# Attention and mixture of experts on one core: the third unit's q and k multiplied like the first two, and a reordered end of the attention

### What is the reference?

```python
def layernorm(x):
    return (x - x.mean(-1)) / sqrt(x.var(-1) + 1e-5)

# x, ctx: [32, 64, 128]
h = layernorm(x)
q, k, v = heads(h @ W_Q), heads(ctx @ W_K), heads(ctx @ W_V)
q, k = xpos(q), xpos(k, downscale=True)   # a * cos_s + swap_pairs(a) * sin_s
sim = (q @ k.T) * decay_mask
ret = sim @ v
ret = (ret - ret.mean(-1)) / sqrt(ret.var(-1) + 1e-5)      # per head
gate = silu(h @ g_w.T + g_b)
x = x + (ret * gate) @ out_w.T + out_b

h = layernorm(x)
scores = softmax(h @ Wg + bg)
e = argmax(scores)
y = silu(h @ W1[e] + b1[e]) @ W2[e] + b2[e]
x = x + y * scores[e]
```

### What does the change do?

- The third unit's q and k and their swapped twins come from PE, as those of the first two. DVE multiplies both by the tables out of PSUM: q right behind the second unit's, k between the two halves of the first unit's mask. The DMA swap begins with the fourth unit. The product that centres the weights of gate and values moves behind the first scores; the values and gate of the second unit are projected into `bank_x` ahead of the first half of its products.
- The floors are the bias of ACT's square roots, one root for each tile in place of one for each part. The transposition of the floors, its copy and the products that added the floors are gone.
- The variances of the second part come behind the last unit's first products, and those of the third part behind its second products and one start of the projection; the rest of PE's closing list is put in another order.
- POOL's addition of the output bias and DVE's scaling of the last gate move to ACT and POOL. The second norm subtracts the mean and multiplies, so DVE's product of mean and inverse root is gone.

```diff
         attn = sb("attn", [P, TOKENS])
+        third_q_parts = attn[:, 0:2 * UNIT].rearrange("p (s n) -> p s n", s=2)
         rows = sb("rows", [P, TILES, 2 * D + EXPERTS])
...
         turn_banks = [bank_x, bank_y]
-        var_banks = [bank_x, bank_x, bank_y] + [score_banks[:, 0, :]] * 2
+        var_banks = [bank_x, bank_y, score_banks[:, 0, :], score_banks[:, 3, :], score_banks[:, 0, :]]
         x1_banks = [score_banks[:, 1 + r, 0:2 * WIDE] for r in range(3)] + [product_banks[:, r, 0:2 * WIDE] for r in range(2)]
...
                 b = m % SWAPS
-                sp.wait_ge(qk_copied, m - 1)
+                sp.wait_ge(qk_copied, m - 2)
                 for odd in range(2):
...
                 b = m % SWAPS
-                pool.wait_ge(swapped[b], 32 * ((m - 2) // SWAPS + 1))
+                pool.wait_ge(swapped[b], 32 * ((m - 3) // SWAPS + 1))
                 pool.wait_ge(k_summed, m)
...
             def add_k(m):
-                if m < 2:
+                if m < 3:
                     pool.wait_ge(k_rotated, m + 1)
                 else:
-                    pool.wait_ge(k_multiplied, m - 1)
+                    pool.wait_ge(k_multiplied, m - 2)
+                if m >= 2:
                     pool.wait_ge(scores_done, m - 1)
...
-
-            def add_out_bias(c):
-                pool.wait_ge(xT_in[c + 1], 16)
-                pool.wait_ge(out_bias_in, 16)
-                cols = slice(QUARTER * c, QUARTER * c + QUARTER)
-                pool.tensor_scalar(xT_plus_b[:, cols], xT[:, cols], out_bias[:, 0:1], None, ALU.add
-                                   ).then_inc(late_xb_done, 1)
...
                 for t in range(*PARTS[g]):
-                    last = pool.tensor_scalar(rows[:, t, 0:D], rows[:, t, D:2 * D], rstd2[:, t:t + 1], shift2[:, t:t + 1],
-                                              ALU.mult, ALU.add)
+                    last = pool.tensor_scalar(rows[:, t, 0:D], rows[:, t, D:2 * D], mean_var2[:, t, 0:1], rstd2[:, t:t + 1],
+                                              ALU.subtract, ALU.mult)
                 last.then_inc(xn2_done, 1)
...
             add_q(1)
+            add_q(2)
+            add_k(2)
             roots(0)
-            for m in range(UNITS - 2):
+            add_gate_bias(0)
+            for m in range(1, UNITS - 2):
                 add_q(m + 2)
...
             add_gate_bias(UNITS - 2)
-            square(0)
             add_gate_bias(UNITS - 1)
-            square(1)
-            square(2)
-            for g in range(4):
+            for g in range(3):
+                square(g)
+            for g in range(len(PARTS)):
                 scale_gate(g)
-                if g == 0:
-                    add_out_bias(3)
             for g in range(len(PARTS)):
...
             act.dma_start(cst[:, CENTRE_FROM:EARLY_CONSTS], consts[:, CENTRE_FROM:EARLY_CONSTS]).then_inc(causal_in, 16)
+            act.dma_start(out_bias[:, :], out_b).then_inc(out_bias_in, 16)
             act.wait_ge(warm_zeroed, 1)
...
             def head_roots(g):
-                first, end = PARTS[g]
-                act.wait_ge(hvar_done, max(g + 1, 2))
-                nc.scalar.activation(head_std[:, first:end, :],
-                                     var_banks[g][:, HEADS * first:HEADS * end].rearrange("p (t h) -> p t h", h=HEADS), ACT.Sqrt
-                                     ).then_inc(hstd_done, 1)
+                if g == 0:
+                    act.wait_ge(floors_done, 1)
+                act.wait_ge(hvar_done, g + 1)
+                for t in range(*PARTS[g]):
+                    last = nc.scalar.activation(head_std[:, t, :], var_banks[g][:, HEADS * t:HEADS * t + HEADS], ACT.Sqrt,
+                                                bias=head_eps[:, t:t + 1])
+                last.then_inc(hstd_done, 1)
...
             split_q(0, range(GH // 2))
+            add_out_bias(0)
+            add_out_bias(1)
             act.wait_ge(wgv_done, 1)
...
                                  ).then_inc(wgv_copied, 1)
-            split_q(1, range(GH // 2))
-            copy_qk(2)
-            split_q(1, range(GH // 2, GH - 1))
+            split_q(1, range(GH - 1))
             copy_values(0, bank_y)
...
             copy_qk(3)
-            for c in range(2):
-                add_out_bias(c)
+            split_q(2, range(GH // 2))
+            copy_values(1, bank_x)
+            even_heads(0)
             copy_gate(0, bank_y).then_inc(gv_copied, 1)
-            add_out_bias(2)
-            for m in range(1, UNITS - 1):
+            copy_gate(1, bank_x).then_inc(gv_copied, 1)
+            split_q(2, range(GH // 2, GH))
+            copy_qk(4)
+            close_gate(0)
+            for m in range(2, UNITS - 1):
                 split_q(m + 1, range(GH // 2))
...
                 close_gate(m - 1)
-            act.wait_ge(floors_turned, 1)
-            nc.scalar.activation(eps_rows[:, :], bank_x[0:TILES, 0:P], ACT.Copy).then_inc(floors_copied, 1)
             close_gate(UNITS - 2)
-            even_heads(UNITS - 2)
             close_gate(UNITS - 1)
             nc.scalar.activation(unused[:, 1:2], warm[:, 0:1], ACT.Sqrt)
+            even_heads(UNITS - 2)
             head_roots(0)
+            square_unit(UNITS - 2)
             head_roots(1)
-            square_unit(UNITS - 2)
+            even_heads(UNITS - 1)
             head_roots(2)
-            even_heads(UNITS - 1)
             square_unit(UNITS - 1)
+            add_out_bias(2)
+            head_roots(3)
+            head_roots(4)
+            add_out_bias(3)
             act.wait_ge(late_consts_in, 32)
             nc.scalar.activation(before_ones[:, 0, :], const("before"), ACT.Copy).then_inc(converted, 1)
-            head_roots(3)
-            head_roots(4)
             for u in range(5):
...
                 dve.wait_ge(k_summed, m)
-                rotate(k_parts, (bank_y, product_banks[:, 0, :])[m], rotary[1]).then_inc(k_rotated, 1)
+                rotate(k_parts, (bank_y, product_banks[:, 0, :], product_banks[:, 0, :])[m], rotary[1]).then_inc(k_rotated, 1)
...
             def rotate_q(m):
-                if m < 2:
+                if m < 3:
                     dve.wait_ge(q_done, m + 1)
-                dve.wait_ge(q_summed, m)
-                if m < 2:
-                    rotate(q_parts, (bank_x, product_banks[:, 1, :])[m], rotary[0]).then_inc(q_rotated, 1)
+                if m != 2:
+                    dve.wait_ge(q_summed, m)
+                if m < 3:
+                    into = third_q_parts if m == 2 else q_parts
+                    rotate(into, (bank_x, product_banks[:, 1, :], bank_x)[m], rotary[0]).then_inc(q_rotated, 1)
                 else:
-                    dve.wait_ge(swapped[m % SWAPS], 32 * ((m - 2) // SWAPS + 1))
+                    dve.wait_ge(swapped[m % SWAPS], 32 * ((m - 3) // SWAPS + 1))
                     nc.vector.tensor_tensor(q_parts[:, :, :].rearrange("p s (b i) -> p s b i", b=UB),
...
             rotate_q(1)
+            rotate_q(2)
             dve.wait_ge(causal_in, 16)
...
                 mask_scores(m, 0)
-                if m >= 1:
+                if m == 0:
+                    rotate_k(2)
+                else:
                     odd_heads(m - 1)
...
                     statistics(0, QT)
-                if m < UNITS - 2:
+                elif m < UNITS - 2:
                     rotate_q(m + 2)
...
-            def scale_last_gate():
-                first, end = PARTS[4]
-                dve.wait_ge(hrstd_done, 5)
-                dve.wait_ge(gate_done, UNITS)
-                nc.vector.tensor_tensor(gate_rstd[:, first:end, :].rearrange("p t (h d) -> p t h d", d=HD),
-                                        gate[:, first:end, :].rearrange("p t (h d) -> p t h d", d=HD),
-                                        head_rstd[:, first:end, :].unsqueeze(3).broadcast_to([P, end - first, HEADS, HD]),
-                                        ALU.mult).then_inc(last_gate_rstd_done, 1)
-
...
                 dve.wait_ge(std2_done, g + 1)
-                inverted = step(nc.vector.reciprocal(rstd2[:, tiles], std2[:, tiles]))
-                dve.wait_ge(dve_step, inverted)
-                nc.vector.scalar_tensor_tensor(out=shift2[:, tiles], in0=mean_var2[:, tiles, 0], scalar=-1.0,
-                                               in1=rstd2[:, tiles], op0=ALU.mult, op1=ALU.mult).then_inc(rstd2_done, 1)
+                nc.vector.reciprocal(rstd2[:, tiles], std2[:, tiles]).then_inc(rstd2_done, 1)
...
                 n = end - first
+                dve.wait_ge(rstd2_done, 3 if end == EARLY_ROUTED else len(PARTS))
                 tiles = slice(first, end)
...
             invert_heads(1)
+            odd_heads(UNITS - 1)
             invert_heads(2)
-            odd_heads(UNITS - 1)
             close_attention(0)
...
             invert_heads(4)
-            scale_last_gate()
             close_attention(2)
...
                 pe.wait_ge(ctx_in[PIECE_OF[m]], 16)
-                if m == 2:
```

(106 more changed lines are left out.)

### What did one profiled run look like?

One profiled execution on the slowest core, in us unless ns is written; L12 is line 12 of the kernel. 1 busy time (PEld: TensorE's weight loads), 2 busy tenths in 40 slices (PEclk: granted clock), 3 DMA queues, 4 the chain that ended last, 5 costly groups with the idle time before them and its releaser, 6 DMA issues.

```text
span 139.5 us, 4391 instructions
## 1 busy us (share of the span) xinstructions
PE 114.2 (82%) x1439; PEld 93.7 (67%) x1439; DVE 86.8 (62%) x260; ACT 70.5 (51%) x208; POOL 80.2 (57%) x101
## 2 busy tenths in 40 slices
PE   6989856999998689999801686699999999999820
PEld 2778443875785488999500232599999999999710
DVE  0097459888987564349989993346666566555310
ACT  2236857488897763223645000345666555666600
POOL 3062357977999967510793008777774665455550
PEclk9999998699999997799996558999999999999995
DMA  4993438411168992000089701433432111111110
GB/s 123 285 326 103 150 117 233 138 42 71 51 230 305 386 413 115 0 5 0 0 301 271 53 0 39 117 106 96 117 89 74 38 40 42 40 38 42 40 38 0
DMA packets 13317, 16.30 MB, mean 117 GB/s; under 512 B 3952, under 2 KB 9840, under 8 KB 13296
## 3 DMA queue, kind: packets, MB, share of 16 engines
q1 hardware_dynamic: 11440, 12.38, 28.3%
q0 software_dynamic: 1280, 3.22, 8.0%
q10 hardware_dynamic: 576, 0.43, 1.0%
HBM read 11.23 MB, written 3.22 MB: 104 GB/s over the span
## 4 chain that ended last, share of the span: by engine, by line
PE 47%; POOL 17%; issue 13%; DVE 11%; DMA 7%; ACT 1%; ACTq 0%; POOLq 0%; DVEq 0%
PE product_banks L1225 15%; PE score_banks L1217 7%; PE bank_y L1217 7%; DMA token_rows<-expert_weights 5%; POOL k_parts L327 5%; POOL rstd L359 3%; PE bank_y L954 3%; DVE stats L748 2%; POOL k_sum L338 2%; POOL gate L350 2%; DMA got_rows<-token_rows,indices 2%; PE score_banks L1079 2%; POOL got_rows L418 2%; POOL q_sum L344 2%; PE product_banks L1029 2%
## 5 line engine op out<-in xcount | busy, mean ns | idle before, releaser
L1225 PE MATMUL product_banks<-w_all,squares 128*128 x184 | 24.8, 278 | 0.7 <-ACT squares L610 0.7
L610 ACT ACTIVATE squares<-bank_y,b_all 128x128 f32<-128x128 f32 x48 | 13.7, 368 | 22.2 <-PE bank_y L1217 22.2
L418 POOL DMA_INDIRECT got_rows<-token_rows,indices x16 | 16.8, 1052 | 13.9 <-DMA token_rows<-expert_weights 9.3
L423 POOL DMA_INDIRECT out<-got_rows,indices x16 | 16.5, 1032 | 13.5 <-DVE got_rows L925 13.5
L1225 PEld LDWEIGHTS product_banks<-w_all,squares 128*128 128x128 f32 x184 | 22.3, 191 | 1.0 <-issue 0.9
L680 DVE TENSOR_TENSOR sim<-score_banks,cst 128x1024 f32<-128x1024 f32 x16 | 19.4, 1217 | 3.0 <-PE score_banks L1010 3.0
L446 ACT ACTIVATE q_heads<-q_sum,cst 128x256 f32<-128x256 f32 x30 | 13.7, 503 | 8.0 <-POOL q_sum L344 8.0
L925 DVE SCALAR_TENSOR_TENSOR got_rows<-product_banks,got_rows 128x128 f32 x23 | 8.1, 351 | 15.4 <-PE product_banks L1225 15.4
L610 ACT ACTIVATE squares<-score_banks,b_all 128x128 f32<-128x128 f32 x44 | 12.6, 369 | 8.0 <-PE score_banks L1217 8.0
L1029 PE MATMUL product_banks<-sim,strips 64*32 64x128 f32 x512 | 11.5, 292 | 3.0 <-DVE retT L688 2.1
L954 PE MATMUL bank_y<-warm 128*128 128x512 bf16 x24 | 10.2, 591 | 4.1 <-DVE slot_parts L851 2.9
(11 more groups left out here) (175 smaller groups left out, 216.2 us busy)
## 6 DMA issues: line engine op xcount, KB each, us to landing
w_all<-in_w SPq DMA_DIRECT2D x8, 512.0 KB, 7.2
rows<-rows SPq DMA_DIRECT2D x12, 128.0 KB, 2.8
token_rows<-rows SPq DMA_DIRECT2D x3, 512.0 KB, 4.0
x_all<-in_x SPq DMA_DIRECT2D x4, 256.0 KB, 5.2
xT<-in_x_t SPq DMA_DIRECT2D x3, 256.0 KB, 5.1
ctxT<-in_ctx SPq DMA_DIRECT2D x3, 256.0 KB, 5.3
b_all<-in_b SPq DMA_DIRECT2D x1, 512.0 KB, 11.2
token_rows<-rows SPq DMA_DIRECT2D x2, 256.0 KB, 4.5
```

The costliest lines, as they stand in the source:

```text
L418: pool.indirect_dma_start(out=got_rows[:, t, :], out_offset=None, in_=token_rows[:, :], in_offset=bass.IndirectOffsetOnAxis(ap=indices[:, ...
L423: pool.indirect_dma_start(out=out[:, :], out_offset=bass.IndirectOffsetOnAxis(ap=indices[:, t:t + 1], axis=0), in_=got_rows[:, t, D:2 * D] ...
L610: last = nc.scalar.activation(hiddenT[r][:, c, :], h_bank[:, P * c:P * c + P], ACT.Silu, bias=b1_all[:, bass.ds((v & (EXPERTS - 1)) * HC + ...
L1225: last = mm(y_banks[r][:, 0:D], hiddenT[r][:, c, :], w2_all[:, bass.ds(experts[i] * (HC * D) + c * D, D)], start=(c == 0), stop=(c == HC - 1))
```

### How long did it take before?

| what | before |
|---|---|
| device time, median of three runs | 144.32 us (141.51 to 144.42) |
| profiled execution: its own time | 141.35 us |
| profiled execution: span of the profile | 139.5 us |
| busy PE, DVE, ACT, POOL | 82%, 62%, 51%, 57% |
| chain that ended last: PE, POOL, issue, DVE, DMA | 47%, 17%, 13%, 11%, 7% |
| last products of the attention end | 55.1 us |
| transfer of the routing's weights is issued | 75.4 us |
| the experts' first product starts | 87.7 us |

### What did the forecast say?

It took DVE's wait for the third unit's twin (2.5 us) and variances ahead of PE's last products (2.7) as binding: 5.2 off 141.35 gives 136.2, off the slowest run 139.2; it put 137.3, range 134.2 to 140.8.

### Faster or slower?

Change in run time: +5.3%.

The changed kernel took 149.09 us (148.88 to 149.17), the kernel before beside it 142.95 us (141.51 to 144.42); the ratio is 1.0531, with a 95% interval of 1.0505 to 1.0556: 5% slower. The kernel before spreads from run to run, from 138.1 to 144.5 us in all, so every ratio in this document is taken over the fast runs of both kernels alone, those within 1.5% of the fastest of the same kernel beside them.

What follows compares the result with a forecast made beforehand.

Steps and rivals of the forecast that it cites:

- the second norm as a small gain: Closing: dropping DVE's shift products (0.17 us each) and last gate scaling (0.42) saves perhaps 0.5 us; ACT's roots may return 0.5.
- PE's closing list at some 13 us, as before: From the last products on, PE's work stays almost the same, some 13 us, so most of the gain reaches the third part's attention.
- 2.7 forecast: Closing: with fewer variances ahead on PE, the last products end at about 52.4 us instead of 55.1, 2.7 us earlier.
- The front: Third unit: no DMA wait for its twin; ACT then holds its scores, starting at about 19.5 to 20; gain counted 2.5 us.
- The rival: ACT's output biases, earlier gate copies and sixteen roots delay scores and variances beyond the gains: about 147 us; slower given 0.04.

### Why was the prediction wrong?

The prediction was 137.3 us, faster; the kernel took 149.1, slower by 5%. The main cause is one operation that the prediction did not price: POOL's second norm now subtracts, and the subtraction makes each of its sixteen instructions 0.80 us long where the addition took 0.44. With the old form alone put back, the changed kernel took 140.4 us, 8.7 less; with the new form alone put into the kernel before, that took 149.7 us, against 142.1 (138.1 to 144.5) beside it. The rest of the miss, from 140.4 to 137.3, is less than the halved clock of PE's closing was seen to cost (4.4 us, below).

- **The step that failed: the second norm as a small gain.** The prediction counted only what DVE saves, the product for the shift at 0.17 us each, and let POOL's side stand at its old length, so it took DVE's statistics and routing for what releases the transfer of the routing's weights. In the trace POOL's sixteen instructions went from 7.1 to 14.6 us busy: from 444 to 799 ns at the median, and up to 1,911 ns for two near the end. Rows that had been ready 1.0 us ahead of the routing's weights (74.4 against 75.4) came 7.2 us behind them (83.3 against 76.2), so an engine off the chain became the chain, and the first gather started at 90.5 and not 83.7.
- **The queue order that passed the delay on.** SyncE issues the weights' transfer behind the five transfers of the rows. The weights were ready at 76.2, but their transfer started only at 83.75 and took 5.88 us, longer than those of the rows (2.3 to 3.4 at the median). No run here issued the weights first.
- **What stretched the last ones.** The two long instructions of POOL, 1.55 and 1.91 us, lie between 79.1 and 82.5 us, where DVE compares to build the lanes (79.5 to 82.0); the other fourteen stay between 0.79 and 0.90. With the new form in the kernel before, two of 1.55 and 1.91 us lie beside the same work. The Trainium skill, in "SBUF — State Buffer", section "Who interferes with whom", says that a VectorE instruction with two inputs in SBUF contends with a GpSimd instruction that reads SBUF. The trace agrees in the place, but not for every such instruction: a shorter compare of DVE with two inputs (0.43 us, from 78.63) ran beside an instruction of POOL that took 0.81. Transfers are not what stretches them: between 76 and 77 us, at 354 GB/s, they took 0.79 to 0.90. No run here took the overlap away alone.
- **PE's closing list at some 13 us, as before.** From the first start of the projection to its last product, PE took 16.5 us (53.4 to 69.9), at 1.2 GHz for most of it; the kernel before took 12.6 (55.1 to 67.6). With the norm put back alone it was 14.1 us. With the norm put back and eight products on zeros in the gaps ahead, the clock stayed at 2.4 GHz, the list took 11.3 us (52.1 to 63.4), and the kernel 136.0 us against 140.4 without them. So the lost clock took back what the new order gained at its start: the last products ended 1.6 us earlier (2.7 forecast), yet the third part's attention started 1.8 us later. Whether the order itself is worth the 2.7 us stays open: the kernel before loses clock in its closing too (54 to 58 us in its profile), and it was not run with products on zeros.
- **The late rows cost the clock once more.** PE had nothing to do from 86.3 to 93.7 us, and its clock was at half when the experts' first product ran: eight products in 2.07 us, against 1.15 before. A lag of 6.9 us at the first product had grown to 7.9 by 99 us, while the clock was still at half (0.50 up to 98 us, 0.87 in the next two), and was 7.9 at the end of the span.
- **The front: right in kind, nearly right in size.** With the third unit's twin from PE, DVE masks at once, and the last scores start 2.1 us earlier (2.5 forecast). The third unit's scores came at 21.4 us, not at 19.5 to 20. By the timeline ACT held them, as was said, but it started later: it waited 2.00 us for PE's product of the second unit's values, until 18.4, and so ended the gates' copies at 20.2 and the last planes at 21.0.
- **The rival named the wrong engine.** The slower case blamed ACT, with its biases, gate copies and sixteen roots, and said about 147 us. That this is near the measured 149.1 is luck. ACT did delay the third unit's scores by some 1.5 us against the forecast, but the last scores were early all the same. In the closing ACT waited for PE ahead of the roots (3.16 us ahead of the second part's), and with PE's clock held up the closing list took 11.3 us with all sixteen roots in it.

### What carries over to other kernels?

Before an algebraic form is changed, look up what each operation costs on the engine that runs it, even when the number of instructions and their shape and type are the same; one instruction of each form in a trace tells it. An engine off the chain has only so much slack as its next consumer leaves (here 1.0 us): put the slack beside the duration before a term is dropped. And when a reordering opens a gap on PE or moves narrow products together, read the granted clock of the next 10 us, since what was saved in the gap can be paid back at half clock.

### What did the runs show of the hardware that was not expected?

- POOL's tensor by two per-partition scalars, 128x128 float32: multiply and add, 0.44 us, add and multiply, 0.44 and 0.53 in its two instructions; with a subtraction in the first or the second place 0.78 to 0.89 us. A mean read from every second word cost the same as one without gaps (782 and 784 ns).
- The same POOL instruction took 1.55 and 1.91 us while DVE built its lanes of 128x512 half-precision numbers, and no more than 0.90 while transfers ran at 354 GB/s.
- Eight products on zeros, about 2 us of PE's time in gaps, kept the clock at 2.4 GHz through the closing, in which it was otherwise at 1.2 GHz for some 9 to 13 us in this order and some 4 in the profile of the kernel before; three of four runs took 136 us, one 142.5.
